# Two-layer graph network, 4096 nodes: another way to carry the ones column, another order in the last block, and the words' transposes moved behind the first quarter of the sums

## What was changed

- The columns of x1 are 256, not 257. A normed row is first shifted by a fifteenth of its column 128; VectorE does that, with one more small instruction a tile. GpSimd then (`fix`) saves column 128 and writes the ones (and zeros) into its place before the tile leaves for DRAM, and puts it back where the second layer needs the row itself (`own_rows`).
- The weights are read by 5 transfers in place of 17. What was a subtraction of row 128 on GpSimd is now four 32-bit matmuls on TensorE at step 25 of the first block, against a constant matrix (`fold`), and four additions on VectorE at step 28.
- The last block has its own code: all four tiles have buffers of their own and go through TensorE, VectorE, ScalarE and GpSimd in a staggered order; the products of the A sums of two tiles start before the E sums are split; the bias is added by a one-row matmul; ScalarE scales the A product and normalises three of the four tiles.
- In the first layer the eight transposes of a tile's words come after the first quarter of the sums of the tile ahead, next to the two transposes of the pooled tile, and no longer before that quarter.

The diff, cut to its core:

```diff
--- before.py
+++ after.py
@@ constants and buffers @@
+OWN = 7
-DROPPED = P
+ONES = P
+SHIFT = 1.0 / 15.0
+FOLD = -1.0 / 240.0
-    DR = D + 1
-    x1_dram = nc.dram_tensor("x1_parts", [N, 2 * DR], F32, kind="Internal").ap()
+    x1_dram = nc.dram_tensor("x1_parts", [N, 2 * D], F32, kind="Internal").ap()
...
+        xe4, _, at = sb("xe4", [P, TPB, 2 * D], F32, at=a_slB)
+        ones4, _, at = sb("ones4", [P, P], F32, at=at)
+        w4, _, at = sb("w4", [P, TPB, D], F32, at=a_X)
...
-        qE_last, qA_last = [bank[4], bank[6], bank[2], bank[0]], [bank[5], bank[7], bank[3], bank[1]]
+        qE_last, qA_last = [bank[4], bank[6], bank[0], bank[1]], [bank[5], bank[7], bank[2], bank[3]]
@@ sync engine: words and weights in and out @@
-                sp.wait_ge(s_x1, m + 1)
+                sp.wait_ge(s_fix, 2 * m + 2)
-            kept = ((0, P, 0, 0), (0, P - 1, 1, DROPPED + 1), (P - 1, P, 1, DROPPED))
-            for p0, p1, c, d in kept:
-                sp.dma_start(Wsa_sb[p0:p1, c, 0:D], Wsa[d:d + p1 - p0, :]).then_inc(s_w3, 16)
-                sp.dma_start(Wg_sb[p0:p1, c, 0:D], Wg[d:d + p1 - p0, :]).then_inc(s_w3, 16)
-                for a, v in enumerate((Wa, Wb)):
-                    sp.dma_start(Wg_sb[p0:p1, c, D + a:D + a + 1],
-                                 v[0:1, d:d + p1 - p0].rearrange("o (p b) -> (o p) b", b=1),
-                                 allow_slow_non_contiguous=True).then_inc(s_w3, 16)
-            for a, W in enumerate((Wsa, Wg)):
-                sp.dma_start(Wrow[:, a, 0:D], on_all(W[DROPPED:DROPPED + 1, :])).then_inc(s_w3, 16)
+            sp.dma_start(Wsa_sb[:, :, 0:D], Wsa.rearrange("(c p) n -> p c n", p=P)).then_inc(s_w3, 16)
+            sp.dma_start(Wg_sb[:, :, 0:D], Wg.rearrange("(c p) n -> p c n", p=P)).then_inc(s_w3, 16)
             for a, v in enumerate((Wa, Wb)):
-                sp.dma_start(Wrow[:, 1, D + a:D + a + 1], on_all(v[:, DROPPED:DROPPED + 1])).then_inc(s_w3, 16)
+                sp.dma_start(Wg_sb[:, :, D + a:D + a + 1], v[0:1, 0:D].rearrange("o (c p) -> p c o", p=P),
+                             allow_slow_non_contiguous=True).then_inc(s_w3, 16)
             sp.dma_start(bgB[:, :], on_all(bg.rearrange("(o n) -> o n", o=1))).then_inc(s_w3, 16)
...
+            sp.wait_ge(s_step, NT * (NB - 1))
             for t in range(TPB):
-                xe_in(last + t, t)
+                sp.dma_start(xe4[:, t, :], x1_dram[rows_of(last + t, t), :]).then_inc(s_xe4, 16)
             for t in range(TPB):
-                res_out(last + t, t)
+                if t < TPB - 1:
+                    sp.wait_ge(s_res4, t + 1)
+                else:
+                    sp.wait_ge(s_res4b, 1)
+                sp.dma_start(out[rows_of(last + t, t), :], w4[:, t, :]).then_inc(s_out4, 16)
             for i in range(2):
-                sp.wait_ge(s_out[i], 16 * NT // 2)
+                sp.wait_ge(s_out[i], 16 * (NT - TPB) // 2)
+            sp.wait_ge(s_out4, 16 * TPB)
@@ GpSimd @@
+            def fix(m, i):
+
+                hi, lo = x1p[:, i, ONES:ONES + 1], x1p[:, i, D + ONES:D + ONES + 1]
+                pool.wait_ge(s_x1, m + 1)
+                past(pool)
+                pool.tensor_tensor(xones[:, bass.ds(tile_of(m), 1)], hi.bitcast(F32), lo.bitcast(F32), ALU.add)\
+                    .then_inc(s_fix, 1)
+                pool.wait_ge(s_fix, 2 * m + 1)
+                pool.tensor_tensor(x1p[:, i, :].rearrange("p (a n) -> p a n", n=D)[:, :, ONES],
+                                   consts[:, 3:5], consts[:, 3:5], ALU.mult).then_inc(s_fix, 1)
+
             def tile(m, t):
+                if there(m - 4) and there(m - 1):
+                    fix(m - 4, t % 2)
...
+            def own_rows(p, nt, t):
+                i = t % 2
+                pool.wait_ge(s_xe[i], 32 * p + 16 * (t // 2) + 16)
+                pool.tensor_tensor(xe[:, i, ONES:ONES + 1], xones[:, bass.ds(nt, 1)],
+                                   xe[:, i, D + ONES:D + ONES + 1], ALU.add).then_inc(s_xf, 1)
+
             for k in range(NT):
                 low(k, k)
                 if k in (6, 13):
                     tile(NT + (k + 1) // 7, (k + 1) // 7)
-                if k == 23:
-                    pool.wait_ge(s_w3, 16 * 17)
+                if k in (3, 9, 16):
+                    fix(NT - 3 + k // 6, (NT - 3 + k // 6) % 2)
+                if k == 20:
+                    pool.wait_ge(s_x1out[0], 16 * NT // 2)
+                    pool.wait_ge(s_x1out[1], 16 * NT // 2)
+                    pool.memset(fold[:, :, :], FOLD).then_inc(s_foldc, 1)
+                    pool.wait_ge(s_foldc, 1)
+                    pool.memset(fold[0:1, 1, :], 1.0 / 16.0).then_inc(s_foldc, 1)
+                if k == 29:
+                    pool.wait_ge(s_wsum, 2 * KC)
+                    pool.memset(Wsa_sb[0:1, 1, 0:D], 0.0).then_inc(s_wd, 1)
+                    pool.memset(Wg_sb[0:1, 1, :], 0.0).then_inc(s_wd, 1)
                     pool.memset(Wsa_sb[:, 0, D:DG], 0.0).then_inc(s_wd, 1)
-                    pool.memset(Wsa_sb[:, 1, DR:DG], 0.0).then_inc(s_wd, 1)
-                    pool.tensor_copy(Wsa_sb[:, 1, D:DR], ident[:, P - 1:P]).then_inc(s_wd, 1)
-                if 24 <= k < 28:
-                    whole, row, n = ((Wsa_sb, 0, D), (Wg_sb, 1, DG))[(k - 24) // KC]
-                    pool.tensor_tensor(whole[:, k % KC, 0:n], whole[:, k % KC, 0:n], Wrow[:, row, 0:n], ALU.subtract)\
-                        .then_inc(s_wd, 1)
+                    pool.memset(Wsa_sb[:, 1, D + 1:DG], 0.0).then_inc(s_wd, 1)
+                    pool.tensor_copy(Wsa_sb[:, 1, D:D + 1], ident[:, 0:1]).then_inc(s_wd, 1)
...
+            last = (NB - 1) * TPB
+            pool.memset(ones4[:, :], 1.0).then_inc(s_one4, 1)
+            pool.wait_ge(s_xe4, 16 * TPB)
+            pool.tensor_tensor(xe4[:, :, ONES], xones[:, last:last + TPB], xe4[:, :, D + ONES], ALU.add)\
+                .then_inc(s_xl4, 1)
             for t in range(TPB):
-                nt = (NB - 1) * TPB + t
-                norm_scale(t % 2, s_mv, nt + 1, s_rstd1, nt)
+                pool.wait_ge(s_xl4, 1 + t)
+                pool.tensor_scalar(xe4[:, t, D:2 * D], xe4[:, t, D:2 * D], 0.5, None, ALU.add).then_inc(s_xl4, 1)
+                pool.wait_ge(s_xl4, 2 + t)
+                pool.tensor_tensor(xe4[:, t, 0:D], xe4[:, t, 0:D], xe4[:, t, D:2 * D], ALU.add).then_inc(s_x4, 1)
+            for t in range(TPB):
+                pool.wait_ge(s_mv4, t + 1)
+                pool.tensor_tensor(vr4[:, t:t + 1], mv4[:, t, 1:2], consts[:, 2:3], ALU.add).then_inc(s_vr4, 1)
+                if t < TPB - 1:
+                    pool.tensor_tensor(nm4[:, t, 0:1], mv4[:, t, 0:1], consts[:, 1:2], ALU.mult).then_inc(s_nv4, 1)
+                pool.wait_ge(s_vr4, t + 1)
+                pool.tensor_tensor(rs4[:, t:t + 1], vr4[:, t:t + 1], consts[:, 0:1], ALU.pow).then_inc(s_rs4, 1)
+                if t < TPB - 1:
+                    pool.wait_ge(s_nv4, t + 1)
+                    pool.wait_ge(s_rs4, t + 1)
+                    pool.tensor_tensor(nm4[:, t, 1:2], nm4[:, t, 0:1], rs4[:, t:t + 1], ALU.mult).then_inc(s_nm4, 1)
@@ ScalarE, the last block @@
-            for pair in range(0, TPB, 2):
-                for t in (pair, pair + 1):
-                    gates((NB - 1) * TPB + t, t % 2)
-                for t in (pair, pair + 1):
-                    tanh((NB - 1) * TPB + t, t % 2)
+
+            def gates4(t):
+                act.wait_ge(s_lg4, t + 1)
+                act.activation(eg4[:, t, :], lg4[:, t, :], ACT.Exp, scale=-1.0).then_inc(s_eg4, 1)
+
+            def scaled4(t):
+                act.wait_ge(s_gr4, t + 1)
+                act.activation(w4[:, t, :], qA_last[t][:, 0:D], ACT.Copy, scale=gr4[:, t, 1:2]).then_inc(s_wA4, 1)
+
+            def tanh4(t):
+                act.wait_ge(s_w4, t + 1)
+                act.activation(w4[:, t, :], w4[:, t, :], ACT.Tanh, scale=0.5).then_inc(s_th4, 1)
+
+            def normed4(t):
+                act.wait_ge(s_r4, t + 1)
+                act.wait_ge(s_nm4, t + 1)
+                act.activation(w4[:, t, :], r4[:, t, :], ACT.Identity, bias=nm4[:, t, 1:2], scale=rs4[:, t:t + 1])\
+                    .then_inc(s_res4, 1)
+
+            gates4(0)
+            gates4(1)
+            scaled4(0)
+            scaled4(1)
+            tanh4(0)
+            tanh4(1)
+            gates4(2)
+            scaled4(2)
+            gates4(3)
+            normed4(0)
+            tanh4(2)
+            scaled4(3)
+            normed4(1)
+            tanh4(3)
+            normed4(2)
@@ VectorE @@
-                dve.tensor_copy(x1p[:, i, 0:D], ui).then_inc(s_c0, 1)
+                dve.tensor_scalar(shift[:, i:i + 1], u[:, ONES:ONES + 1], SHIFT, None, ALU.mult).then_inc(s_shift, 1)
+                dve.wait_ge(s_shift, m + 1)
+                dve.tensor_scalar(x1p[:, i, 0:D], ui, shift[:, i:i + 1], None, ALU.add).then_inc(s_c0, 1)
                 dot(m, t, 0)
                 dve.wait_ge(s_c0, c + 7)
```

(193 more changed lines are left out.)

34 lines of the change are left out of this document (19 added, 15 removed).

## The computation

```python
deg = maximum((adj != 0).sum(-1), 1)
# first layer
a_norm = rsqrt(deg)[own] * (adj + eye) * rsqrt(deg)[own]      # both factors are the row's: (adj + eye) / deg
x = layernorm(x + relu((a_norm @ x + x) @ W0 + b0))
# second layer
h = x @ Wsa
scores = (h @ asa_left)[:, None] + (h @ asa_right)[None, :]
e = where(adj != 0, exp(-leaky_relu(scores, 0.01)), 0)
x_a = (e / (e.sum(1) + 1e-5)) @ h
x_b = adj @ (x @ Wg) + bg
gate_a = sigmoid(concat([adj @ x, x]) @ Wa.T + ba)            # gate_b with Wb, bb
x = layernorm(x + sigmoid(gate_a * x_a + gate_b * x_b))
```

## The kernel as it stood

| what | value |
| --- | --- |
| median of three runs | 998.19 us (997.22 to 998.33) |
| profiled execution, and its span | 998.3 us, 996.5 us |
| busy share: PE, PE weight loads, DVE, ACT, POOL | 95%, 78%, 71%, 68%, 46% |
| granted TensorE clock over the span | 0.988 |
| 40 to 270 us (first layer): PE, DVE, ACT, POOL busy of 230 us; clock; DMA share | 226.8, 198.5, 157.1, 68.0; 1.00; 0.92 |
| 378.0 to 385.1 us: PE busy; clock; DMA share | 0.00; 0.72; 0.66 |
| 430 to 975 us (second layer): PE, DVE, ACT, POOL busy of 545 us; clock | 541.8, 370.1, 391.7, 302.8; 1.00 |
| 978.3 to 996.5 us: PE, DVE, ACT, POOL busy of 18.2 us; clock | 3.0, 13.0, 2.2, 3.0; 0.69 |
| DVE in 60 to 260 us: idle until PE's sums, over 22 tiles | 12.7 us |

### Profiler output for the unedited kernel

How to read it: one execution, slowest core, us unless ns; L and a number is a source line. 1 busy time by engine, 2 the same in 40 slices (tenths; PEclk the granted TensorE clock), 3 DMA queues, 4 the chain that set the end, 5 groups by cost and what they waited for, 6 DMA issues and landing times.

```text
span 996.5 us, 17510 instructions
## 1 busy us (share of the span) xinstructions
PE 948.8 (95%) x4426; PEld 777.1 (78%) x4426; DVE 702.8 (71%) x1470; ACT 679.2 (68%) x1266; POOL 454.9 (46%) x564
## 2 busy tenths in 40 slices
PE   4989999999999996999999999999999999999993
PEld 3778888888888865788788788888878878878882
DVE  5498888888888842477577657657747757765766
ACT  6767666666664865767867867777776686786751
POOL 1233223322332645555555555645555555555551
PEclk9999999999999998999999999999999999999997
DMA  9999989898863325444362424333333434242421
GB/s 333 329 339 328 358 277 266 278 276 268 272 209 132 105 108 192 177 140 149 112 228 101 159 95 146 102 137 122 106 137 100 148 111 143 100 159 95 146 77 43
DMA packets 54624, 176.94 MB, mean 178 GB/s; under 512 B 6682, under 2 KB 21050, under 8 KB 45754
## 3 DMA queue, kind: packets, MB, share of 16 engines
q1 hardware_dynamic: 54586, 176.53, 53.0%
HBM read 159.68 MB, written 16.83 MB: 177 GB/s over the span
## 4 chain that ended last, share of the span: by engine, by line
PE 89%; SPq 4%; DMA 2%; DVE 2%; ACT 1%; issue 1%; POOL 0%; POOLq 0%; ACTq 0%; DVEq 0%
PE bank L1081 22%; PE bank L1182 12%; PE bank L1183 12%; PE bank L1186 11%; PE bank L1172 11%; PE bank L1171 11%; PE bank L1200 5%; PE bank L1070 2%; DMA raw<-in_adj_dram 1%; PE bank L1097 1%; SPq L409 1%; SPq L303 1%; DMA xs<-x_parts 1%; PE bank L1089 1%; PE bank L1100 1%
## 5 line engine op out<-in xcount | busy, mean ns | idle before, releaser
L511 POOL TENSOR_TENSOR elo<-em,ehi 128x512 fp32r<-128x512 f32 x256 | 339.9, 1328 | 279.4 <-ACT ehi L657 278.8
L886 DVE SCALAR_TENSOR_TENSOR em<-bank,qsr,af 128x512 f32<-128x512 f32 x256 | 191.1, 749 | 202.0 <-ACT bank L648 196.0
L1081 PE MATMUL bank<-X,af 128*128 128x512 f32 x1024 | 252.7, 400 | 5.8 <-DVE X L738 5.3
L644 ACT ACTIVATE af<-adjw 128x512 fp32r (+1 forms) x256 | 161.3, 630 | 109.2 <-PE bank L1172 106.2
L1081 PEld LDWEIGHTS bank<-X,af 128*128 128x128 f32 x1024 | 189.9, 191 | 44.6 <-issue 6.3
L1171 PE MATMUL bank<-af,xs 128*128 128x512 f32 x512 | 202.7, 396 | 7.6 <-DMA xs<-x_parts 7.6
L1182 PE MATMUL bank<-ehi,xs 128*128 128x512 f32 x512 | 204.5, 399 | 3.3 <-DVE otE_lo L895 1.8
L1172 PE MATMUL bank<-af,xs 128*128 128x512 f32 x512 | 202.7, 396 | 0.0
L1183 PE MATMUL bank<-ehi,xs 128*128 128x512 f32 x512 | 201.9, 394 | 0.0
L648 ACT ACTIVATE bank<-slB,nsr 128x512 f32 (+1 forms) x256 | 172.9, 675 | 6.7 <-DVE em L886 6.7
L1186 PE MATMUL bank<-elo,xs 128*128 128x512 f32 x512 | 160.9, 395 | 0.4 <-POOL elo L511 0.4
(11 more groups left out here) (98 smaller groups left out, 979.6 us busy)
## 6 DMA issues: line engine op xcount, KB each, us to landing
xs<-x_parts SPq DMA_DIRECT2D x64, 1028.0 KB, 5.0
raw<-in_adj_dram SPq DMA_DIRECT2D x128, 512.0 KB, 5.0
x_parts<-x1p SPq DMA_DIRECT2D x32, 257.0 KB, 5.3
xe<-x_parts SPq DMA_DIRECT2D x32, 257.0 KB, 4.1
X_in<-in_x_dram SPq DMA_DIRECT2D x8, 512.0 KB, 8.7
xres<-in_x_dram SPq DMA_DIRECT2D x32, 128.0 KB, 3.7
adj_spill<-adjw SPq DMA_DIRECT2D x2, 2048.0 KB, 7.9
adjw<-adj_spill SPq DMA_DIRECT2D x2, 2048.0 KB, 9.7
```

Source lines behind the costliest of these rows:

```text
L511: pool.tensor_tensor(elo[:, k % EH_SLOTS, :], em[:, k % EM_SLOTS, :], ehi[:, k % EH_SLOTS, :].bitcast(F32), ALU.subtract).then_inc(s_elo, 1)
L644: act.activation(af[:, k % AF_SLOTS, :], chunk, ACT.Copy, bias=-ZERO).then_inc(s_af, 1)
L886: dve.scalar_tensor_tensor(out=em[:, k % EM_SLOTS, :], in0=e1x[0 if first else k % 2][:, :], scalar=qsr[:, col:col + 1], in1=af[:, k % AF_ ...
L1081: ins = pe.matmul(bank[i][:, :], af0[:, unit, j * P:(j + 1) * P], X[:, unit * JU + j, :], start=(unit == 0 and j == 0), stop=(unit == UNIT ...
```

## Forecast, written ahead of the run

TensorE was taken to bound both layers, except for one hole and the tail. 998.2 us less 7.5 (hole net of fold), 8 (tail) and 1 (first layer) gave 981.7, say 982 us, range 975 to 990.

## Timing with the edit

Faster: a run takes 2.7% less time than it did.

The changed kernel took 971.16 us (median of four runs, 970.57 to 972.03) against 998.21 us: a ratio of 0.9732, 95% interval 0.9715 to 0.9749. That is 27 us less, where 16 us less were forecast, and outside the range of 975 to 990 us.

The account below looks back on a forecast made before the run.

Parts of the forecast that it names:

- The hole in the first block: Second layer, 377.5 us: TensorE waits for x1 behind weights' transfers, restarts slowly; five transfers hold under 8 us; 9 us gained.
- The fold: Four 32-bit matmuls on TensorE in the second layer's first block, estimated to give back about 1.5 us.
- The last block: Tail after the last step: staggering its two pairs, which ran one after the other, ends the kernel 8 us earlier.
- The first layer: Moved transposes save at most one switch of kind per tile; VectorE's extra 0.3 us fits idle time; 1 us gained.
- The strongest case against: First layer: later words, longer chain make VectorE late, 0.7 us a tile, 22 us over 32 tiles; 1004 us; slower 0.04.

## Afterwards

### Why the prediction was wrong: it took the pace of the matmuls as given

**The main cause of what was missed: where the stationary operand lies.** Of the 27.7 us that the profiled span lost, 13.6 came from faster matmuls in the second layer, 9.3 from the hole in its first block, 7.3 from the last block; the fold took 1.5 back, and the second layer began 1.0 later. The forecast had the last three and not the first. This is the step that failed: it held the 2560 large matmuls of the second layer at their old pace, put no term for them in the sum and gave no reason, and looked only for waits around them. (The stationary operand is the slice of 128 columns of x1 that TensorE loads as weights; the moving operand is the tile of 512 columns that it multiplies by them.) The shorter rows of x1 (256 columns for 257) also moved the stationary slices. Worked out from the two kernels' buffers: before, the four slices of a tile began 0, 516, 1028 and 1544 bytes into it and the tiles lay 2056 bytes apart, so that 31 of the buffer's 32 slices were no multiple of 512 bytes away from the moving operands; after it, all are. With that a matmul takes 227 ns from start to start, where it took 233 on average, and a step 2.27 us for 2.33. The 229 steps between the fold and the last one, with the products between them, take 12.8 us less for it, and the first 23 steps 0.8. The moves of buffers show it: the changed kernel with its stationary buffer moved by 4 bytes took 2.32 us a step and 0.9867 of the kernel before, and moved by 32 or 64 bytes 2.33 us and 0.988; with all buffers moved by 32 bytes together it kept 2.27 us and 0.973, and with the moving operands' buffers moved alone it was slow again, 2.33 us and 0.987. The same 229 steps took 578.3 us before and 565.5 in the changed kernel; 577.4, 579.4 and 579.6 with the stationary buffer moved by 4, 32 and 64 bytes; 565.5 with all moved, and 579.5 with the moving operands' buffers moved alone. So the distance between the two counts, not the address, and not the length of the transfers. Why the distance matters inside the chip no run here shows. Nor do the runs part the moving operands' buffers from the others that went with them.

The Trainium skill ("TensorE: Matmul & The Clock Gate", "Step-by-step: what each phase is for") says that loading the next weights takes no SBUF bandwidth from the running matmul, since the two have read ports of their own. Going by that rule alone, one would not expect the place of one against the other to matter. The 4-byte move, worth 13.5 us by its ratio, says that here it does, and the measurement decides; whether the two reads get in each other's way, or something else depends on the distance, no run here shows.

**The hole in the first block: right, in cause and in size.** In the kernel before, TensorE waited 7.59 us for a group of x1 whose transfer stood in the queue behind the weights' transfers. The forecast gave 9 us for that wait and the slow restart, and under 8 us, an estimate, to the five transfers of the changed kernel. The two steps that it fell in gained 9.3 us; the five transfers leave in 2.4 us. The forecast did not say why three transfers stood for 14.7 us. They were three of the four over 127 partitions (the first of the four left in 0.29 us): in the kernel before, with these cut into 112 and 15 partitions and all else as it was, the queue needed 10.2 us for 20.9, TensorE did not wait, and the ratio was 0.9909, 9 us. The Trainium skill ("DMA: Bandwidth & Descriptors", why a DMA increments its semaphore by 16 and not by 1) says that a transfer is spread over the largest number of engines, up to 16, that divides its slowest dimension, so that 127 partitions go to a single one. By that rule, an estimate, 112 get 16 engines and 15 get 15. The times on the queue agree (0.40 to 1.48 us for the pieces, where three of the whole ones took 3.67 to 5.66); the number of engines itself was not read here.

**The fold: right in size, by luck in part.** The fold is the four 32-bit matmuls that replace the subtraction of row 128 from the weights. 1.5 us were forecast, 1.54 us measured between the sums before it and behind it. But the forecast took its 1.5 us from eight transposes of 128 columns in 0.8 us, and four matmuls of about 256 columns have as many columns in all, so that by columns those rows give 0.8 us. The trace has two records, of 0.19 us each, for each of the four calls; the forecast gave no reason for such a doubling.

**The last block: right within a microsecond, though its parts do not add up to it.** 8 us were forecast from 9 us for 48 products, 1 us for the biases and 4.5 us for the last tile's chain. That is 14.5 us, where the trace before has 20.3 from the first product to the last normalisation (973.76 to 994.08 us), so that the parts give 5.8 us and not 8. The changed kernel took 14.55 us (951.88 to 966.43): products and biases 9.3, the rest of the last tile's chain 5.3. Another 1.5 us came from where the forecast had no term: the first product starts 2.76 us after the last step's start, where it was 4.26, as the A products no longer wait for the split of the E sums. Together the trace has 7.3 us less from the start of the last step. With the old code put back in the changed kernel the ratio rose by 0.0075, and in its profiled execution the stretch took 6.35 us longer; the last microsecond of the 7.3 goes with the clock, which in the kernel before had fallen sooner: 24 products took 4.51 us there at a granted clock of 0.65, and 3.17 us at 1.00 with the same code in the changed kernel. Why it fell sooner no run shows.

**The first layer: wrong in size, small.** 1 us was forecast from fewer changes between transposes and sums, the words' transposes standing behind the first quarter of the sums. A tile takes 9.11 us in either order, and the changed kernel with the old order had a ratio of 0.9728, the same. The matmuls of the sums start 7.42 us in all for 7.49 (one slow return of 321 ns in place of two of 314), but the ten transposes take 1.01 us for 0.93, since only one of them, and no longer two, overlaps the sums behind it: the last transpose of a group holds TensorE for 28 ns and the others for 109. The second layer began 1.0 us later than before; the other profiled kernels here began it anywhere between 319.0 and 323.1 us, and this one microsecond is not put down to the change.

**The strongest case against: it did not come.** It had VectorE, with the longer chain of each tile, late for TensorE in the first layer, and the time at 1004 us. VectorE was busier, 180.3 us for 174.7 between 60 and 260 us, and TensorE was busy in all of those 200 us in both kernels.

### What to carry to other kernels

When a change moves or reshapes a buffer that TensorE loads weights from, measure the start-to-start time of its matmuls first, by their place in the loop; a busy engine that waits for nothing may still be running below its pace. Keep stationary slices a multiple of 512 bytes from the moving operands (the distance shown good here), and beware of rows with one more column, which shift every slice behind the first. Do not cut a transfer into 127 partitions and one; 112 and 15, or a layout that allows 128, leaves the queue free.

### What the runs showed of the hardware

- At the granted clock of 1.00 a matmul of 512 columns starts every 227 ns in the kernels where stationary and moving operand lie a multiple of 512 bytes apart. With the stationary buffer moved by 32 or 64 bytes it starts every 231 to 236 ns (an alternation of about 232 and 235, or of 231 and 236 ns), and with rows of 257 columns every 226 to 244 ns, 233 on average.
- With a move of 16 bytes both paces occur in one kernel, and from the second block on the pace changes only at a group of other matmuls or at a new block: 2.33 us a step ahead of one group, 2.27 behind it.
- Also in the good layout, matmuls behind a change of kind are slow for a while: after the transposes of the first layer 321 ns and then 224 to 236 ns for some eight more, before the 227 ns come back.
- Three of four transfers over 127 partitions, one behind the other, held the issuing queue for 3.67, 5.40 and 5.66 us; the weights' transfers over 128, 112 or 15 partitions left in 0.35 to 1.48 us.
